# Adding a token's last three weighed expert rows on TensorE instead of VectorE, with a third unit output buffer and a new order of the work

### Which function is being tuned?

```python
def _L0_ffn_ref(x, router_w, ...):             # B*S = 128*126 tokens, D = 128
    topk_p, topk_i = jax.lax.top_k(router_probs, 6)
    topk_p = topk_p / (jnp.sum(topk_p, axis=-1, keepdims=True) + 1e-09)
    ...                                        # tokens sorted by expert, capacity C
    hg = jnp.einsum('ecd,efd->ecf', expert_in, w_gate)
    hu = jnp.einsum('ecd,efd->ecf', expert_in, w_up)
    expert_out = jnp.einsum('ecf,edf->ecd', jax.nn.silu(hg) * hu, w_down)
    sparse = segment_sum(fg[:, None] * expert_out.reshape(-1, D), dst, num_segments=N + 1)[:N]
    return shared_out + sparse.reshape(B, S, D)
h = h + _L0_ffn_ref(_layernorm(h), ...)
```

### What does the change do?

For each sequence VectorE still multiplies the six rows by their gates (`m`) and adds the upper three to the lower three (`t`). Its next two additions and the buffer `ysum` are gone; instead TensorE multiplies each of the three rows with the identity and accumulates the products in PSUM, which also turns them. The combine's TensorE step is now one per sequence instead of one per group, and a gather waits for that step before it refills `yg`. `yo` has three buffers instead of two. The leads and patiences of `Schedule` are new, with separate leads for the units of the first two segments.

```diff
-OB = 2
+OB = 3
-C_DVE = [f"{step}{q}" for q in range(GS) for step in ("m", "t", "u", "v")]
+C_DVE = [f"{step}{q}" for q in range(GS) for step in ("m", "t")]
 LEAD = {
...
-    "seg": {"table": 4142, "tabm": 3783, "row": 4351, "scatter": 2592, "landed": 9543},
-    "unit": {"load": 2684, "T": 3047, "xT": 2676, "G": 2648, "ge": 10650, "gm": 2207, "L": 2190, "h": 2959, "H": 12179, "hT": 2413,
-          "Y": 1661, "yo": 3673, "put": 19539},
-    "comb": {"gather": 22793, "weigh": 14804, "turn": -3467, "loadh": 14790, "out": 18799, "put": 11734},
+    "seg": {"table": 2780, "tabm": 1195, "row": 3952, "scatter": -941, "landed": -2102},
+    "unit0": {"load": -11612, "T": -1780, "xT": -2393, "G": -1731, ...},
+    "unit1": {"load": -7247, "T": -1397, "xT": -2116, "G": -1256, ...},
+    "unit": {"load": -148, "T": -148, "xT": -148, "G": -148, "ge": -148, "gm": -148, "L": -148, "h": -198, "H": -300, "hT": -148,
+          "Y": -148, "yo": -148, "put": -79},
+    "comb": {"gather": -2, "weigh": 523, "turn": 523, "loadh": 425, "out": 554, "put": 1389},
 }
-PATIENCE = {"DVE": 0.38}
+PATIENCE = {"ACT": 0.24, "DVE": 0.57}
...
-                step("comb", f"weigh{q}", b, "DVE", 2.08, [("comb", f"gather{q}", b), ("comb", "turn", b - 1)])
-            step("comb", "turn", b, "PE", .7, [("comb", "weigh3", b)])
+                step("comb", f"weigh{q}", b, "DVE", 1.6, [("comb", f"gather{q}", b)])
+                step("comb", f"turn{q}", b, "PE", .7, [("comb", f"weigh{q}", b)])
...
-        ysum = sb("ysum", [T, GS * D])
...
             def combine(step, b):
-                need(c_dve, did(C_DVE, "v3", b))
-                M = own_bank("comb", "turn", b)
-                for s in range(GS):
-                    last = nc.tensor.transpose(M[:, s * T:(s + 1) * T], ysum[:, s * D:(s + 1) * D], ident)
+                q = int(step[-1])
+                n = GS * b + q
+                need(c_dve, did(C_DVE, f"t{q}", b))
+                M = own_bank("comb", "turn0", b) if q == 0 else passing("comb", "turn0", b)
+                for j in range(TOP_K // 2):
+                    last = mm(M[:, q * T:(q + 1) * T], yg[0:T, n % YB, j * D:(j + 1) * D], ident, start=j == 0, stop=j == TOP_K // 2 - 1)
                 last.then_inc(c_pe, 1)
...
                 if i % TOP_K == 0 and n >= YB:
                     old = n - YB
-                    pool.wait_ge(c_dve, did(C_DVE, f"v{old % GS}", old // GS))
+                    pool.wait_ge(c_pe, old + 1)
...
                 tt(buf[:, 0:3 * D], buf[:, 0:3 * D], buf[:, 3 * D:6 * D], add).then_inc(c_dve, 1)
-                after("t")
-                tt(buf[:, 0:D], buf[:, 0:D], buf[:, D:2 * D], add).then_inc(c_dve, 1)
-                after("u")
-                if b >= 1:
-                    dve.wait_ge(c_pe, b)
-                tt(ysum[:, q * D:(q + 1) * D], buf[:, 0:D], buf[:, 2 * D:3 * D], add).then_inc(c_dve, 1)
```

More of the change, by code:

```diff
@@ L53 @@
          ("rt", "router"): 1, ("rt", "rank"): 1, ("sh", "sh_g"): 1, ("sh", "sh_u"): 1, ("sh", "sh_d"): 1,
-         ("unit", "T"): 1, ("unit", "G"): 1, ("unit", "H"): 1, ("unit", "Y"): 1, ("seg", "tabm"): 1, ("comb", "turn"): 1}
+         ("unit", "T"): 1, ("unit", "G"): 1, ("unit", "H"): 1, ("unit", "Y"): 1, ("seg", "tabm"): 1, ("comb", "turn0"): 1}
 GIVES = {("a1", "z0"): ["zf"], ("a1", "z1"): ["zi"], ("a1", "z2"): ["zh"], ("a2", "sq"): ["center"], ("a2", "rs"): ["var"],
@@ L61 @@
          ("sh", "shg"): ["sh_g"], ("sh", "sh_h"): ["sh_u"], ("sh", "h1s"): ["sh_d"], ("unit", "xT"): ["T"], ("unit", "h"): ["G"],
-         ("unit", "hT"): ["H"], ("unit", "yo"): ["Y"], ("seg", "row"): ["tabm"], ("comb", "out"): ["turn"]}
+         ("unit", "hT"): ["H"], ("unit", "yo"): ["Y"], ("seg", "row"): ["tabm"], ("comb", "out"): ["turn0"]}
 A1_PE = ["zf", "zi", "zh"]
@@ L159 @@
 LEAD = {
[12 rows of a table removed]
[L172 to L175, removed]
-    "seg": {"table": 4142, "tabm": 3783, "row": 4351, "scatter": 2592, "landed": 9543},
-    "unit": {"load": 2684, "T": 3047, "xT": 2676, "G": 2648, "ge": 10650, "gm": 2207, "L": 2190, "h": 2959, "H": 12179, "hT": 2413,
-          "Y": 1661, "yo": 3673, "put": 19539},
-    "comb": {"gather": 22793, "weigh": 14804, "turn": -3467, "loadh": 14790, "out": 18799, "put": 11734},
[5 rows of a table added]
+          "osq": -3211, "den": -5175, "ove": -1901, "ors": -137, "on": -229, "turn": 1100, "og": -1404, "wo": -1609, "r": -2999},
[6 rows of a table added]
+    "rt": {"router": 33500, "top": 17672, "match": 20074, "mask": -1272, "rank": 5758, "exp": 1751, "pos": -351, "gates": 18743,
+          "pages": 3913, "keys": 27437, "rows": 10467, "pick": 5500},
+    "sh": {"sh_g": -13, "she": 1111, "shm": -1168, "shs": -974, "shg": -3139, "sh_u": 1814, "sh_h": -722, "sh_d": 78, "h1s": 17722,
+          "store": -1081},
+    "seg": {"table": 2780, "tabm": 1195, "row": 3952, "scatter": -941, "landed": -2102},
[6 rows of a table added]
+    "comb": {"gather": -2, "weigh": 523, "turn": 523, "loadh": 425, "out": 554, "put": 1389},
 }
-PATIENCE = {"DVE": 0.38}
+PATIENCE = {"ACT": 0.24, "DVE": 0.57}
 class Schedule:
@@ L246, in __init__ @@
                 n = GS * b + q - YB
-                after = [("unit", "put", UNIT0[s] + UNITS[s] - 1)] + ([("comb", f"weigh{n % GS}", n // GS)] if n >= 0 else [])
+                after = [("unit", "put", UNIT0[s] + UNITS[s] - 1)] + ([("comb", f"turn{n % GS}", n // GS)] if n >= 0 else [])
                 step("comb", f"gather{q}", b, "POOL", TOP_K * TRANSFER, after)
-                step("comb", f"weigh{q}", b, "DVE", 2.08, [("comb", f"gather{q}", b), ("comb", "turn", b - 1)])
-            step("comb", "turn", b, "PE", .7, [("comb", "weigh3", b)])
+                step("comb", f"weigh{q}", b, "DVE", 1.6, [("comb", f"gather{q}", b)])
+                step("comb", f"turn{q}", b, "PE", .7, [("comb", f"weigh{q}", b)])
             step("comb", "loadh", b, "SP", .1, [("comb", "put", b - 1), ("sh", "store", min(b + 1, GROUPS - 1))])
-            self.work[("comb", "out", b)] = ("DVE", .7, [("comb", "turn", b), ("comb", "loadh", b)], [("comb", "out", b - 1)] if b else [])
+            self.work[("comb", "out", b)] = ("DVE", .7, [("comb", "turn3", b), ("comb", "loadh", b)], [("comb", "out", b - 1)] if b else [])
             self.work[("comb", "put", b)] = ("SP", .1, [("comb", "out", b)], [("comb", "put", b - 1)] if b else [])
@@ L258, in due @@
         line, name, i = key
-        turn, kind = float(i), name
+        turn, kind, lead = float(i), name, line
         if line == "unit":
@@ L262, in due @@
             turn = FIRST[s] + SEGS[s] * (i - UNIT0[s]) / UNITS[s]
+            lead = f"unit{s}" if s < 2 else "unit"
         elif line in ("seg", "comb") and name[-1].isdigit():
@@ L266, in due @@
             turn = float(LAST[i] if name == "landed" else FIRST[i])
-        return PERIOD * turn + LEAD[line][kind]
+        return PERIOD * turn + LEAD[lead][kind]
     def run(self):
@@ L594, in store_unit @@
                 if k == UNIT0[s] and s >= COPIES:
-                    sp.wait_ge(c_dve, did(C_DVE, "v3", LAST[s - COPIES]))
+                    sp.wait_ge(c_dve, did(C_DVE, "t3", LAST[s - COPIES]))
                 r = (k - UNIT0[s]) * UT * TILE
@@ L679, in _ @@
                 ("unit", "H", 0): lambda k: (hT_done, k + 1), ("unit", "Y", 0): lambda k: (yo_done, k + 1),
-                ("seg", "tabm", 0): read(tab_dve, TAB_DVE, "row"), ("comb", "turn", 0): lambda b: (o_dve, b + 1),
+                ("seg", "tabm", 0): read(tab_dve, TAB_DVE, "row"), ("comb", "turn0", 0): lambda b: (o_dve, b + 1),
             }
@@ L1506, in weigh @@
                 tt(buf[:, 0:3 * D], buf[:, 0:3 * D], buf[:, 3 * D:6 * D], add).then_inc(c_dve, 1)
-                after("t")
-                tt(buf[:, 0:D], buf[:, 0:D], buf[:, D:2 * D], add).then_inc(c_dve, 1)
-                after("u")
-                if b >= 1:
-                    dve.wait_ge(c_pe, b)
-                tt(ysum[:, q * D:(q + 1) * D], buf[:, 0:D], buf[:, 2 * D:3 * D], add).then_inc(c_dve, 1)
             def finish(b):
-                dve.wait_ge(c_pe, b + 1)
+                dve.wait_ge(c_pe, GS * (b + 1))
                 dve.wait_ge(hr_in, 16 * (b + 1))
-                tt(hr[:, :], hr[:, :], passing("comb", "turn", b)[:, 0:N], add).then_inc(o_dve, 1)
+                tt(hr[:, :], hr[:, :], passing("comb", "turn0", b)[:, 0:N], add).then_inc(o_dve, 1)
             def make_eye():
```

### Where does the old version spend its time?

The page is one execution under the profiler, slowest core; times in us unless marked ns, Lnnn a source line. Parts: engine busy times, 40 slices in busy tenths (PEclk is TensorE's granted clock), DMA queues, the critical chain, the costliest instruction groups (busy, mean ns, idle before and its releaser), DMA issues.

```text
span 2684.1 us, 42289 instructions
## 1 busy us (share of the span) xinstructions
PE 2188.0 (82%) x12283; PEld 1611.6 (60%) x12283; DVE 1935.8 (72%) x5507; ACT 1954.5 (73%) x3553; POOL 1722.1 (64%) x1541
## 2 busy tenths in 40 slices
PE   4787779999999999999999999999898888887000
PEld 2454457676666676666666666667676777776000
DVE  4578885787789898888998988889876644445222
ACT  4767777898888889788998887888877776556000
POOL 0035543333777767774777776777767677667776
PEclk8888889999999999899999998999989998878555
DMA  7423333333444444443444433343334455544110
GB/s 160 199 105 124 123 119 98 98 104 100 116 133 116 116 121 125 120 129 104 112 121 118 114 106 92 109 120 110 103 95 125 137 164 154 143 136 141 38 33 25
DMA packets 441408, 309.09 MB, mean 115 GB/s; under 512 B 55519, under 2 KB 420811, under 8 KB 437477
## 3 DMA queue, kind: packets, MB, share of 16 engines
q1 hardware_dynamic: 361140, 208.39, 26.6%
q0 software_dynamic: 73728, 65.37, 9.7%
q10 hardware_dynamic: 6320, 32.63, 3.1%
HBM read 158.66 MB, written 181.40 MB: 127 GB/s over the span
## 4 chain that ended last, share of the span: by engine, by line
PE 40%; ACT 28%; DVE 14%; issue 10%; POOL 7%; DMA 0%; ACTq 0%; SPq 0%; POOLq 0%; DVEq 0%
PE PS L848 8%; PE PS L860 8%; POOL yg L1141 7%; PE PS L772 4%; PE PS L854 3%; ACT hT L1088 3%; ACT s_t L1081 2%; PE PS L645 2%; PE PS L833 2%; ACT xT L1073 2%; ACT ff L1002 2%; PE PS L734 2%; PE PS L638 2%; PE PS L641 1%; ACT yo L1094 1%
## 5 line engine op out<-in xcount | busy, mean ns | idle before, releaser
L1124 POOL DMA_INDIRECT xs<-xtok,rows x768 | 833.6, 1085 | 671.7 <-DVE rows L1437 346.0
L1141 POOL DMA_INDIRECT yg<-ys,rows x768 | 886.3, 1154 | 281.9 <-issue 244.9
L860 PE MATMUL PS<-wdn,hT 64*128 x2560 | 389.8, 296 | 84.3 <-ACT hT L1088 83.1
L860 PEld LDWEIGHTS PS<-wdn,hT 64*128 64x128 f32 x2560 | 330.3, 199 | 196.3 <-issue 193.1
L848 PE MATMUL PS<-wgu,xT 128*128 x2560 | 392.2, 300 | 17.1 <-ACT xT L1073 15.8
L848 PEld LDWEIGHTS PS<-wgu,xT 128*128 128x128 f32 x2560 | 341.2, 205 | 90.8 <-issue 74.5
L1094 ACT ACTIVATE yo<-PS 128x512 f32<-128x512 f32 x320 | 189.2, 591 | 92.0 <-PE PS L860 90.7
L854 PE MATMUL PS<-eye,p_t 128*64 128x128 f32 x1280 | 209.0, 289 | 51.0 <-DVE p_t L1494 50.2
L1487 DVE TENSOR_SCALAR s_t<-s_t 128x256 f32<-128x256 f32 x320 | 102.7, 323 | 198.9 <-ACT s_t L1078 197.0
L1503 DVE TENSOR_TENSOR yg<-yg,gates 126x768 f32<-126x768 f32 x128 | 121.9, 952 | 139.3 <-DMA yg<-ys,rows 139.3
L854 PEld LDWEIGHTS PS<-eye,p_t 128*64 128x64 f32 x1280 | 144.3, 118 | 125.9 <-DVE p_t L1494 68.7
(11 more groups left out here) (260 smaller groups left out, 4721.2 us busy)
## 6 DMA issues: line engine op xcount, KB each, us to landing
xa<-xs SPq DMA_DIRECT2D x320, 256.0 KB
ys<-yo SPq DMA_DIRECT2D x320, 256.0 KB, 2.6
xs<-yg ACTq DMA_DIRECT2D x24, 1152.0 KB, 4.4
xs<-xtok,rows POOLq DMA_INDIRECT x768
yg<-ys,rows POOLq DMA_INDIRECT x768
hs<-h SPq DMA_DIRECT2D x32, 252.0 KB
hr<-hs SPq DMA_DIRECT2D x32, 252.0 KB
out<-hr SPq DMA_DIRECT2D x32, 252.0 KB
```

The costliest lines, as they stand in the source:

```text
L860: last = mm(M[:, t], hT[:, t], wdn[:, bass.ds(e, 128)], start=True, stop=True)
L1124: pool.indirect_dma_start(xs[s % COPIES][0:ROWS[s], :], bass.IndirectOffsetOnAxis(ap=rows[:, b % HELD, i:i + 1].bitcast(u32), axis=0), xto ...
L1141: pool.indirect_dma_start(yg[0:T, n % YB, j * D:(j + 1) * D], None, ys[s % COPIES][0:ROWS[s], :], bass.IndirectOffsetOnAxis(ap=rows[:, b % ...
```

### How fast was the old version?

| | before |
|---|---|
| median of 3 runs | 2677.54 us (2673.23 to 2685.19) |
| profiled execution: its time / its span | 2685.91 / 2684.1 us |
| mean granted TensorE clock | 0.894 of full speed |
| TensorE busy | 2188.0 us (82%) |
| ScalarE busy | 1954.5 us (73%) |
| VectorE busy | 1935.8 us (72%) |
| GpSimd busy | 1722.1 us (64%) |
| chain that ended last | PE 40%, ACT 28%, DVE 14%, issue 10%, POOL 7% |

### What did the forecast say?

TensorE and GpSimd were taken to set the pace together, with GpSimd owning the end. From 2677 us, units ending 50 us later, less 40 us taken back by backlog and order, gave 2688 us, range 2625 to 2745.

### Did it help?

New time over old: 0.9854, so faster.

The changed kernel takes 2637.53 us (median of 3, 2636.01 to 2640.89) against 2677.54 us: ratio 0.9854, 95% interval 0.9828 to 0.9879, 40 us less. The forecast was 2688 us.

The account below looks back on a forecast made before the run.

Parts of the forecast that it names:

- TensorE is one of the two engines that set the pace, so its extra products end the units 50 us later.: Steady stretch, 805 to 1810 us: TensorE busy 939 of 1005 us; products add some 77 us, units end 50 us later.
- The new order takes back, with the backlog, 40 of the 50 us.: Tail: gathers started earlier by the replayed order and a backlog hiding up to 60 us recover 40 us, leaving 10.
- The end belongs to GpSimd, which still has a backlog of some 40 gathers when the last unit is stored.: After 2480 us: GpSimd starts 136 gathers in 204 us; 96 read the last segment, some 40, or 60 us, are backlog.
- The strongest way to the other side: the new order eats most of the backlog of gathers, 2637 us.: Tail: order eats most backlog, TensorE's idle time swallows the products, 40 us less; chance of over 0.5% faster 0.39.
- VectorE's relief lets TensorE fill idle time.: Combine: VectorE loses two 292 ns additions per sequence, 75 us in all; TensorE fills part of 5 us idle per group.
- The third output buffer is worth nothing by itself.: Output copies: ScalarE's copy into the buffer waited for products only, never for a store, so a third gains nothing.
- The chances: Whole kernel: 0.39 faster by over 0.5%, 0.18 within 0.5%, 0.43 slower by over 0.5%.

### Why was the prediction wrong?

The forecast was 2688 us, with 2625 to 2745 as its range, and the kernel took 2637.5 instead of 2677.5: 40 us less where 10 us more was foreseen. The main cause of the 40 us is the new order of the work, together with the work that it was played for. The new leads alone, on a kernel that did all its additions on VectorE as before, brought 34 us (2644.94 against 2678.94 us), while leaving the two additions out at the old order brought nothing clear of noise (ratio 1.0001, 0.9976 to 1.0027). The changed kernel's own order brought 12 us with the additions put back on VectorE (2666.92 us); taking them off it brought the other 29. In the traces the gain is seen on GpSimd, whose gathers end both kernels: after its last scatter it stood idle for 34 us before, mostly for `yg` buffers that VectorE's late combines still held, and for 3 us after the change; the other 18 of the 49 us between the two profiled executions were won by having more gathers done ahead of that scatter.

Point by point:

- **"TensorE is one of the two engines that set the pace, so its extra products end the units 50 us later."** This is the first step that failed. The size was nearly right: the products took 108 us more busy time over the whole kernel, and the forecast's 0.73 us per sequence makes 93. But with the products left out, at the same order, the kernel took 2638.2 us against 2637.5. TensorE's busy share of 93% in the steady stretch was read as a pace; it was only the share of time in which some product was under way. It rose to 96% with the change (961 of 1005 us), and the time fell. GpSimd, the other engine, wasn't full there either: it took 1.52 us per transfer, and 1.43 to 1.45 in the unbroken gathers at the end. The 50 us were put at that, from 77 us of added work, without a row that gives them.
- **"The new order takes back, with the backlog, 40 of the 50 us."** The second step that failed, and the larger one: the order was treated as a correction to a loss. No loss was found (2638.2 us without the products), and new leads alone were worth 34 us.
- **"The end belongs to GpSimd, which still has a backlog of some 40 gathers when the last unit is stored."** Right: 137 gathers were left at the last store before, 96 of which read the last segment. It follows that the end doesn't wait for the last unit, and the forecast moved the end with the units all the same. What delayed the end was GpSimd's idle time in the stretch before, 34 us after the last scatter.
- **"The strongest way to the other side: the new order eats most of the backlog of gathers, 2637 us."** The number was met by luck, the mechanism wasn't. The backlog did not shrink: 142 gathers were left at the last store after the change, and the time from that store to the end went from 207 to 215 us.
- **"VectorE's relief lets TensorE fill idle time."** True only at an order that counts on it, and then it is more than the forecast allowed. Putting the two additions back on VectorE cost 29 us at the changed kernel's order and 37 us at the order that the old leads give, but taking them out of the kernel before gave nothing. The relief is not needed for the gain (34 us came without it, at another order); it is needed by an order that was played for the shorter combine.
- **"The third output buffer is worth nothing by itself."** Right: with two buffers at the same order the kernel took 2632.0 us, and ScalarE never waited for a store.
- **The chances** leaned to slower (0.43 to 0.39), because a known cost was weighed against an unknown order and the unknown was taken as small.

An idea formed from the traces was not borne out either. In the kernel before, VectorE's order has ten places in the last stretch where a unit's product h (of its gate and up results) stands behind the clamp that limits the next unit's exponential; at one of them TensorE stood still for 1.40 us and its granted clock then fell to 0.50. With these ten places mended the kernel before took 2670.5 us against 2674.0, no clear gain. Put into the changed kernel, the same ten places cost 29 us. A good order can be spoiled at ten places; the old one wasn't mended at the same ten. A likely reason is in the trace: at the place looked at, h could have started only 0.5 us sooner, as the ScalarE steps that it needs were late by ScalarE's own order.

Open: which places of the old order hold it near 2675 us. It has 27 more places of that kind ahead of the last stretch, and ScalarE's order has places like the one just told; none of them was tried. `Schedule`'s own play does not tell either: it ends at 2607.0 us for the kernel before, at 2604.5 for the changed one and at 2585.8 for the new leads alone. The mended queue and the relief each moved the last store of one profile by 16 to 19 us (to 2458.5 and 2460.7 us) without moving the median clearly; both together were not tried. Nor was it settled whether the 7 us between the change (2637.5 us) and the new leads alone (2644.9 us) are more than noise, as the intervals of the two ratios (0.9828 to 0.9879 and 0.9835 to 0.989) overlap.

### What carries over to other kernels?

Where four engines each follow a fixed order and are busy some 74 to 96% of the steady stretch, price a change of order by itself and not as a correction: replay the order on the unchanged kernel first, and only then judge the moved work. A busy share of 93% isn't proof of a pace: take the work out at the fixed order and see whether the end moves. Ask which engine's unbroken run forms the end, and what last held it up: here it was a buffer, not the last result. And test relief in both directions, since work added to an order that wasn't played for it cost 29 to 37 us here, where the same work taken out of another order gave nothing.

### What did the runs show of the hardware?

- TensorE's granted clock fell from 1.00 to 0.50 after a stretch in which its longest gap was 1.40 us (with others of 1.33 and 0.32 us shortly before), was back after some 25 us, and the eight products of a unit took 2.08 us instead of 1.16 meanwhile. That these gaps brought the fall about is likely but was not tested by itself.
- The busy time of TensorE isn't additive: against the same kernel with one turn per sequence in their place, the products' own row rose by 90 us (42.0 to 131.9), but the engine's total by 66 us (2171.3 to 2237.0 us). Their own rows read alone overstate what they take from the engine.
- GpSimd started gathers with nothing to wait for at 1.43 to 1.45 us each (342 and 282 of them, idle time taken off), against 1.52 us per transfer in the steady stretch before.
